# Recurrent stage of a perceiver layer: both halves of the stages u, d and o issued together on TensorE, with the projections moved behind them

### Which function is being tuned?

```python
def short_conv(x, w):
    K = w.shape[1]
    xp = jnp.pad(x, ((0, 0), (K - 1, 0), (0, 0)))
    out = sum((xp[:, k:k + x.shape[1], :] * w[:, k] for k in range(K)))
    return jax.nn.silu(out)
...
def step(S, inp):
    qt, kt, vt, gt, bt = inp
    S = S * jnp.exp(gt)[..., None, None]
    mem = jnp.einsum('bhk,bhkv->bhv', kt, S)
    delta = (vt - mem) * bt[..., None]
    S = S + jnp.einsum('bhk,bhv->bhkv', kt, delta)
    o = jnp.einsum('bhk,bhkv->bhv', qt * scale, S)
    return (S, o)
...
q = short_conv(h @ Wq, conv_q_w).reshape(b, t, H, DK)
k = short_conv(h @ Wk, conv_k_w).reshape(b, t, H, DK)
v = short_conv(h @ Wv, conv_v_w).reshape(b, t, H, DV)
...
o = rmsnorm(o, gnorm_w) * jax.nn.silu(gate)
o = o.reshape(b, t, VD) @ Wo
```

### What was edited?

In TensorE's program the second half of u follows its first half at once, with the projection of v or the output projection behind both. The halves of d and then those of o follow one another, and the first half of the next q projection and the first turn of v come after all four. No instruction is added or removed, and no other engine's program is changed.

```diff
                 u_stage(i, 0)
+                u_stage(i, 1)
                 if results:
                     out_proj(quad - 1, 0)
                 elif not even and far:
                     project("v", second, 0)
-                u_stage(i, 1)
                 w_stage(i, 0)
                 if results:
                     out_proj(quad - 1, 1)
...
                 w_stage(i, 1)
                 d_stage(i, 0)
+                d_stage(i, 1)
+                o_stage(i, 0)
+                o_stage(i, 1)
                 if far:
                     project("q", j + 1, 0)
-                d_stage(i, 1)
-                o_stage(i, 0)
                 if inner:
                     v_turn(j, 0)
-                o_stage(i, 1)
                 if far:
                     project("q", j + 1, 1)
```

### What does the profiler show before the change?

How to read it: one execution, slowest core, us unless ns; L and a number is a source line. 1 busy time by engine, 2 the same in 40 slices (tenths; PEclk the granted TensorE clock), 3 DMA queues, 4 the chain that set the end, 5 groups by cost and what they waited for, 6 DMA issues and landing times. The chain is left out here.

```text
span 1810.8 us, 41166 instructions
## 1 busy us (share of the span) xinstructions
PE 1562.3 (86%) x17619; PEld 1299.9 (72%) x17620; DVE 1124.3 (62%) x1681; ACT 858.2 (47%) x1072; POOL 820.3 (45%) x947
## 2 busy tenths in 40 slices
PE   7589999999999998488999999999999999975834
PEld 6457777777777776367887888788888878864712
DVE  6557777777777752644656656565665657434397
ACT  4324555455455541544565546555554655423135
POOL 0147768876877750544524343454424444301000
PEclk9869999999999998688898988999888899976956
DMA  5232122212222100111111110111111021101010
GB/s 215 55 56 46 37 49 52 46 37 55 46 46 43 37 2 1 55 27 40 36 28 37 39 33 16 40 36 38 31 34 37 13 51 19 46 7 48 17 45 24
DMA packets 202993, 73.36 MB, mean 41 GB/s; under 512 B 184188, under 2 KB 193468, under 8 KB 201532
## 3 DMA queue, kind: packets, MB, share of 16 engines
q1 hardware_dynamic: 202812, 70.74, 16.8%
HBM read 43.18 MB, written 8.39 MB: 28 GB/s over the span
## 5 line engine op out<-in xcount | busy, mean ns | idle before, releaser
L893 DVE TENSOR_REDUCE a_chunk_max<-a_ps_r 128x1 f32<-128x402 f32 x512 | 287.4, 575 | 124.3 <-PE a_ps_r L712 113.6
L850 ACT ACTIVATE a_probs<-a_ps_s 128x1024 f32<-128x1024 f32 (+1 forms) x208 | 213.2, 1025 | 260.1 <-PE a_ps_s L740 250.4
L1903 DVE SCALAR_TENSOR_TENSOR d_conv<-d_pj,d_tap_cols,d_conv 128x504 f32<-128x504 f32 x336 | 245.3, 733 | 64.7 <-ACT d_conv L1701 56.6
L657 POOL TENSOR_TENSOR a_probs_lo<-a_probs 128x1024 bf16<-128x1024 f32 x128 | 241.0, 1892 | 69.1 <-ACT a_probs L850 68.7
L712 PE MATMUL a_ps_r<-a_k_both,a_q_twice 128*128 128x402 f32 x512 | 205.0, 407 | 30.1 <-DVE a_chunk_max L893 18.8
L739 PE MATMUL a_ps_s<-a_q_twice,a_k_both 128*128 128x512 f32 (+1 forms) x416 | 176.8, 425 | 0.0
L740 PE MATMUL a_ps_s<-a_q_max,a_k_hi 72*128 72x512 f32 (+1 forms) x416 | 165.3, 397 | 0.0
L756 PE MATMUL a_ps_acc<-a_v_hi,a_probs 128*128 128x65 bf16 (+1 forms) x1664 | 152.4, 195 | 0.2
L757 PE MATMUL a_ps_acc<-a_v_lo,a_probs 128*128 128x64 bf16 (+1 forms) x1664 | 150.2, 194 | 0.0
L712 PEld LDWEIGHTS a_ps_r<-a_k_both,a_q_twice 128*128 128x128 f32 x512 | 100.1, 196 | 65.5 <-DVE a_chunk_max L893 31.9
L1701 ACT ACTIVATE d_conv<-d_pj,d_tap_cols 128x512 f32<-128x512 f32 x112 | 76.5, 683 | 116.7 <-PE d_pj L1384 116.5
(11 more groups left out here) (358 smaller groups left out, 3946.5 us busy)
## 6 DMA issues: line engine op xcount, KB each, us to landing
f_wts<-in_L_xattn_packed_dram SPq DMA_DIRECT2D x8, 1056.0 KB, 14.2
a_q_twice<-q_split SPq DMA_DIRECT2D x32, 256.0 KB, 5.9
a_k_hi<-a_k_both SPq DMA_DIRECT2D x16, 400.2 KB, 3.9
a_kv<-in_ctx_dram SPq DMA_DIRECT2D x16, 384.0 KB
a_q_max<-q_split SPq DMA_DIRECT2D x16, 256.0 KB, 3.4
d_raw_qk<-in_L_attn_qk_dram SPq DMA_DIRECT2D x16, 256.0 KB, 2.7
inv_back<-d_inv_both SPq DMA_DIRECT2D x16, 256.0 KB, 2.0
d_x_both<-inv_back SPq DMA_DIRECT2D x128, 32.0 KB, 2.4
```

The lines of the kernel that those rows point to most:

```text
L657: nc.gpsimd.tensor_tensor(probs_lo[0:w, g % LO_RING, :], probs[0:w, g % RING, :], upper[0:w, g % RING, :], ALU.subtract).then_inc(s["lo_po ...
L850: nc.scalar.activation(probs[0:width(k), g % RING, :], ps_s[g % 2][0:width(k), :], ACT.Exp).then_inc(s["exp_done"], 1)
L893: nc.vector.tensor_reduce(chunk_max[:, rows, c:c + 1], bank[:, 0:MC], AX_X, ALU.max).then_inc(freed[u % 2], 1)
L1903: ins = nc.vector.scalar_tensor_tensor(out=dst, in0=src[:, :, 0:T - d], scalar=taps[:, col, TAPS - 1 - d:TAPS - d], in1=dst, op0=ALU.mult, ...
```

### How fast was the old version?

| | |
|---|---|
| time, median of 3 runs | 1817.28 us (1811.13 to 1817.76) |
| profiled execution: its own time, span | 1812.67 us, 1810.8 us |
| mean granted clock of TensorE | 0.899 |
| TensorE matmul (PE) busy | 1562.3 us (86%) |
| VectorE (DVE) busy | 1124.3 us (62%) |
| ScalarE (ACT) busy | 858.2 us (47%) |
| GpSimd (POOL) busy | 820.3 us (45%) |

### Faster or slower?

Slower: a run takes 0.95% more time than it did.

With the change the kernel takes 1828.46 us (median of six runs, 1825.91 to 1832.66) against 1814.72 us for the kernel before in the same runs. The ratio is 1.0095, 95% interval 1.0062 to 1.0128: slower by about 17 us (the two medians lie 13.7 us apart).

A forecast was written before the change was run, and what follows sets the result against it. The prediction took VectorE, started late by ScalarE's order, to hold TensorE in an iteration's second part. Delays of 38 us, less about 6 for matmul shape changes and some slack, made a net 28: 1845 us, range 1818 to 1866.

The forecast's parts named there:

- VectorE as the bound of the second part of an iteration: Second part of an iteration: VectorE holds TensorE; matmuls of lengths waited 0.59 us for convolution taps, PJ having two banks.
- the gate product alone sets when this work starts: VectorE's long run of work begins with the first half of o times the gate, which waited for ScalarE's squares.
- The delay of the gate product: VectorE, every iteration: gate product begins about 8.7 us after the first d half instead of 6.76, 2 us more.
- The longer wait of w's second half in odd iterations: TensorE, odd iterations: ScalarE's later tap of v and silu precede copies of u and w; wait grows about 1.4 us.
- No large wait inside the run of d and o: TensorE's four halves of d and o: copies out of d fit behind a half of 1.4 us.
- The sum: Whole kernel: odd iterations lose about 3.4 us, even ones 2.0; seven of each 38 us, net 28 us.
- saved changes of matmul shape: TensorE leaves and re-enters the small matmuls less often: about 6 us back over the phase.
- slack: Some slack takes up part of the summed delay, leaving, with the shape saving, a net 28 us.
- two excursions: TensorE leaving and re-entering the small matmuls twice: 0.2 us allowed for each.

### Why was the prediction right in its mechanism, and high in its amount?

The forecast was 1845 us, 28 us slower, with the measured 1828.46 us inside its range of 1818 to 1866. The kernel became 0.95% slower (ratio 1.0095, interval 1.0062 to 1.0128).

**The main cause** is that ScalarE's program still had the tap of the next q projection ahead of the squares of o, while TensorE now made that projection after all of d and o. ScalarE waited idle for a projection with o's first half lying ready; VectorE's gate product, and with it the taps that free the two banks of PJ, came late. With nothing but the squares moved ahead of that tap, and TensorE's order as in the change, the ratio to the kernel before fell from 1.0095 to 0.9959 (interval 0.9935 to 0.9984): the loss in time is gone. Yet the matmuls of lengths still began 1.3 us later in odd iterations than in the kernel before, and 0.3 us in even ones. A higher granted clock of TensorE hid that. Executions of one kernel differ with the clock that they got: in 25 of the kernel before, 0.01 of clock went with about 16 us (an estimate, from a straight line through them). So here are all the executions at a like clock:

| kernel | us, with the granted clock of 0.901 to 0.904 |
|---|---|
| before | 1809.38 and 1809.88 (0.901), 1808.21 (0.902), 1806.58 (0.903), 1803.56 (0.904) |
| the change | 1832.66 (0.901), 1830.61 (0.904) |
| d and o merged alone | 1825.24, 1826.45 and 1826.53 (0.903) |
| u merged alone | 1811.86 and 1813.54 (0.902), 1811.81 (0.903) |
| the change, squares ahead of the tap of q | 1813.38 (0.902), 1814.05 (0.903) |
| the same, also copies of u and w ahead of silu | 1808.69, 1813.02 and 1814.99 (0.904) |

At a like clock the change costs 23 to 27 us, and with the squares moved 5 to 7 us: ScalarE's order makes most of the loss. The two merges alone cost 19 to 20 and 4 to 5 us, together what the change costs, while their measured times don't add up (10 us slower and 7 us faster). The kernel before had such a clock only in its shortest executions: its median was 0.897, that of the change 0.905.

**VectorE as the bound of the second part of an iteration** was right. TensorE was busy for 46 to 49 of every 50 us, and yet the first matmuls of lengths waited for VectorE's taps before (0.59 us) and after (0.59), and moved with them. That the gate product alone sets when this work starts was too simple: with the squares moved it began 1.7 us earlier in even iterations than in the kernel before, and lengths no earlier, as VectorE then waited about 2 us for the turn of v, which TensorE's new order puts behind the projection.

**The delay of the gate product (the first half of o times the gate, on VectorE) by 2 us** was right: counted from the first half of d it began after 8.55 us instead of 6.76, where 8.7 was forecast. With the merge of d and o alone, u left as it was, it moved by 1.8 us in both kinds of iteration.

**The longer wait of w's second half in odd iterations** was right in size, 1.49 us instead of 0.18, and appeared with the merge of u alone as well (1.48 us). But that merge alone did not make the measured time longer (ratio 0.9978, interval 0.9961 to 0.9995): what it costs, 4 to 5 us at a like clock, came back by a higher clock.

**No large wait inside the run of d and o** was right: their four halves ran from 1423.05 to 1428.47 us in one odd iteration, without a gap.

**The sum** was 38 us of delay, less 6 for saved changes of matmul shape and, by what is left to 28, about 4 for slack. Up to lengths the delay was 2.7 us in an odd iteration and 1.8 in an even one, 31.8 us in seven of each. That already holds the saving: from the first half of d to the second q projection 7.85 us instead of 8.24, the 0.4 us that was allowed for two excursions. So 38 less 6 came out. The step that failed is the slack of 4 us: the span of the profiled execution grew by only 15.9 us, and what gave the other 16 us back was chiefly TensorE's granted clock, of which the forecast had no term. In even iterations the stretch between the two halves of lengths, which TensorE alone bounds, took 5.52 us at a clock of 0.69 before and 3.98 us at 1.00 after, 1.5 us; the low stretch now lay over the two projections of k, which wait for VectorE anyway and lost 0.3 us by it. In the profiled executions of before, three of the six odd iterations that have an even one of full length behind them were low for about 10 us (54.8 us long) and three for about 3 (52.05); after, one of six was low for 10 us (57.5 us long), and the others took 54.7. In sum the seven even iterations took as long as before (the first 1.2 us longer, the other six together 1.2 us shorter), and the seven odd ones 13.7 us longer, where 12.5 and 19.3 us of delay had come up to lengths.

Where the clock gave time back is read from one profiled execution of each kernel; that the change ran on the whole at a higher clock is seen in all executions together (0.901 to 0.907 in its six, 0.895 to 0.904 in 25 of the kernel before). What moves a low stretch was not tried, and stays open: so it isn't shown that a reordering brings the higher clock, only that it came with it.

### What carries over to other kernels?

Where engines run their own programs in order, a move on one of them must be made in the programs of the engines that consume its results too: ask for each of them which instruction now stands at its head waiting while ready work lies behind it. A busy share of 90% doesn't tell that an engine is the bound; the short waits that end on another engine's freed buffer do. And before a delay is summed over iterations, look at whether its place is bound by TensorE or by a waiting engine, since half a clock costs time in the first (1.5 us here) and little in the second (0.3 us). Where the granted clock differs between kernels, compare executions that got the same clock before saying what an order costs.

### What did the runs show of the hardware?

TensorE's granted clock was at either 0.50 or 1.00 in stretches of a microsecond, apart from the edges: 1.2 or 2.4 GHz. The Trainium skill, "TensorE: Matmul & The Clock Gate", section "Part 1: The HAM clock gate", gives these two levels, the lower one after idleness; the two levels agree with this trace. What I had not expected is that the clock fell at a moment when TensorE was busy: in the kernel before, it was at 0.50 by 1384 us, where TensorE had been busy without a gap since 1381.66, first on 16 matmuls of two columns and then on the output projection; its gaps before that were of 1.39, 0.92 and 0.82 us within 9 us.

The clock made a change of the order look different from what its waits say: the merge of u alone added 1.3 us of waiting in each odd iteration and was still 0.2% faster, with even iterations 1.5 us shorter from the fifth on.

ScalarE's table load took 1.28 us, and the silu began 1.29 us after the load's start. The Trainium skill, "ScalarE: Activation LUTs", section "What ACT_TABLE_LOAD costs", gives 1283 ns for the load, which agrees, and a drain of about 1380 ns besides, of which this trace shows none.
